# Inverses of the delta rule stored to HBM by groups of four tiles and loaded back once a tile

## The diff under test

Each group of four inverted tiles is stored to a new HBM buffer, d_m, by four transfers from the lanes once its 15 steps are done; a tile's inverse then comes back in one load of 128 partitions, in place of four. The first loads of k and v, q and p move from b = 5 to b = 7, where the first two inverses are loaded too. GpSimd loads experts 2 to 7 one tile earlier in its program and has its later elimination steps dealt out otherwise. In the last tile ScalarE makes its last high half before the last o_high, and VectorE makes the low half of NC - 2 before the last o_low.

```diff
--- before.py
+++ after.py
@@ -46,7 +46,7 @@
 QT, HS = 4, 4
 LP = 128 // HS
 INVERSE = {2: (0, 3), 3: (3, 8), 4: (8, 13), 5: (13, 20), 6: (20, 25), 7: (25, 30)}
-LATER = {0: (30, 34), 1: (34, 37), 2: (37, 40), 3: (40, 44), 4: (44, 49), 5: (49, 51), 6: (51, 55), 7: (55, 57), 8: (57, 60)}
+LATER = {0: (30, 34), 1: (34, 37), 2: (37, 40), 3: (40, 44), 4: (44, 47), 5: (47, 51), 6: (51, 53), 7: (53, 58), 8: (58, 60)}
 LH = H // HS
 ONE = 1
 WSCALE = 64.0
@@ -89,6 +89,7 @@
         d_n = dram("d_n", (NT, TP, C))
         d_pt = dram("d_pt", (NT, TP, 2 * C))
         d_q = dram("d_q", (NT, TP, C))
+        d_m = dram("d_m", (NT, TP, C))
 
         d_x = dram("d_x", (TP, NT, 2 * C), f16)
         d_b = dram("d_b", (2, E * (HID + C)), f16)
@@ -163,7 +164,7 @@
                              for n in ("ld_kv", "ld_q", "ld_p"))
         ld_m = [ctx.enter_context(nc.semaphore(f"ld_m{v}")) for v in range(RING)]
         end_n, end_p = (ctx.enter_context(nc.semaphore(n)) for n in ("end_n", "end_p"))
-        ln_ld, inverted = ([ctx.enter_context(nc.semaphore(f"{n}{q}")) for q in range(QT)] for n in ("ln_ld", "inverted"))
+        ln_ld, inverted, st_m = ([ctx.enter_context(nc.semaphore(f"{n}{q}")) for q in range(QT)] for n in ("ln_ld", "inverted", "st_m"))
 
         lanes_in = [half[:, first:last, :].rearrange("p e n -> p (e n)")[:, 0:4 * LH * CH * CH].bitcast(f32)
                     .rearrange("p (q i h j) -> p q i h j", q=2, i=CH, h=LH)
@@ -178,13 +179,18 @@
                               d_n[4 * q:4 * q + 4, :, :].rearrange("t (c i) w -> (t c) i w", i=CH)
                               [:, :, g * LH * CH:(g + 1) * LH * CH]).then_inc(ln_ld[q], 16)
 
+        def store_inverse(eng, q):
+
+            eng.wait_ge(inverted[q], 2 * (CH - 1))
+            for g in range(HS):
+                eng.dma_start(d_m[4 * q:4 * q + 4, :, :].rearrange("t (c i) w -> (t c) i w", i=CH)
+                              [:, :, g * LH * CH:(g + 1) * LH * CH],
+                              lane_m[q][LP * g:LP * g + LP, :, :, :].rearrange("p i h j -> p i (h j)")).then_inc(st_m[q], 16)
+
         def load_inverse(eng, c):
 
-            at = c % (NT // QT) * B
-            for g in range(HS):
-                eng.dma_start(mtc[c % RING][:, g * LH:(g + 1) * LH, :].rearrange("p h j -> p (h j)"),
-                              lane_m[c // (NT // QT)][LP * g + at:LP * g + at + B, :, :, :]
-                              .rearrange("p i h j -> p i (h j)")).then_inc(ld_m[c % RING], 16)
+            eng.wait_ge(st_m[c // QT], 16 * HS)
+            eng.dma_start(mtc[c % RING][:, :, :].rearrange("p h j -> p (h j)"), d_m[c, :, :]).then_inc(ld_m[c % RING], 16)
 
         def load_kv(eng, c):
             eng.dma_start(kvt[c % DEEP][:, :, :].rearrange("p h d -> p (h d)"), d_kv[c, :, :]).then_inc(ld_kv[c % DEEP], 16)
@@ -343,16 +349,13 @@
                         if b + 1 < B:
                             store_kvq(b + 1)
                         if b == 5:
+                            store_inverse(sp, 0)
+                        if b == 7:
                             for c in range(DEEP):
+                                load_inverse(sp, c)
                                 load_kv(sp, c)
                                 load_q(sp, c)
                                 load_p(sp, c)
-                        if b == 6:
-                            sp.wait_ge(inverted[0], 2 * (CH - 1))
-                            load_inverse(sp, 0)
-                            load_inverse(sp, 1)
-                        if b == 7:
-                            load_inverse(sp, 2)
                         store_scores(b, 1)
                     sp.wait_ge(s_wo, 16)
                     for u in range(3):
@@ -822,6 +825,8 @@
                         sp.wait_ge(qx_done, c - DEEP + 1)
                         load_q(sp, c)
 
+                    store_inverse(sp, 1)
+                    inverse_in(2)
                     kv_q_in(2)
                     inverse_in(3)
                     for c in range(NC - 2):
@@ -834,10 +839,10 @@
                             sp.wait_ge(end_p, 32)
                         sp.wait_ge(o_done, c + 1)
                         load_p(sp, c + 2)
-                        if c + 4 < NC:
-                            if c + 4 in (2 * QT, 3 * QT):
-                                sp.wait_ge(inverted[(c + 4) // QT], 2 * (CH - 1))
-                            inverse_in(c + 4)
+                        if c and c + 3 < NC:
+                            inverse_in(c + 3)
+                        if c in (4, 8):
+                            store_inverse(sp, c // QT + 1)
                         if c == 1:
                             sp.wait_ge(end_n, 32)
                             load_lanes(sp, QT - 1)
@@ -860,8 +865,8 @@
                         spread(kx[u], kvt[v][:, :, 0:D], kx_done)
                         if c == 0:
                             expert_in(pool, 0)
-                        elif c % 2 == 1 and c >= 5:
-                            expert_in(pool, (c - 1) // 2)
+                        elif c % 2 == 0 and c >= 4:
+                            expert_in(pool, c // 2)
                         for at in range(*LATER.get(c, (0, 0))):
                             eliminate(nc.gpsimd, pool, at)
 
@@ -891,14 +896,14 @@
                     def spread_m(c):
 
                         u, v = c % 2, c % RING
-                        dve.wait_ge(ld_m[v], 16 * HS * (c // RING + 1))
+                        dve.wait_ge(ld_m[v], 16 * (c // RING + 1))
                         if c >= 2:
                             dve.wait_ge(wy_done, c - 1)
                         nc.vector.tensor_tensor(
                             mb[u][:, :, :, :], mtc[v][:, :, :].unsqueeze(2).broadcast_to([128, H, 2, CH]),
                             bp[:, c, :, :].unsqueeze(3).broadcast_to([128, H, 2, CH]), ALU.mult).then_inc(mb_done, 1)
 
-                    def expert_low(i):
+                    def expert_low(i, lo=0, hi=2):
 
                         e, w = i // 2, i // 2 % 2
                         if i == 0:
@@ -910,10 +915,12 @@
                                                            ALU.mult, ALU.subtract).then_inc(fs_lo, 1)
                         else:
                             dve.wait_ge(fs_hi, 4 * e + 4)
-                            nc.vector.scalar_tensor_tensor(w_up[4][0:64, e, :], fcs[w][0:64, HID:2 * HID], WSCALE,
-                                                           w_up[1][0:64, e, :], ALU.mult, ALU.subtract).then_inc(fs_lo, 1)
-                            nc.vector.scalar_tensor_tensor(pjl[:, e, :], pjs[w][:, :], WSCALE, pjh[:, e, :],
-                                                           ALU.mult, ALU.subtract).then_inc(fs_lo, 1)
+                            if lo == 0:
+                                nc.vector.scalar_tensor_tensor(w_up[4][0:64, e, :], fcs[w][0:64, HID:2 * HID], WSCALE,
+                                                               w_up[1][0:64, e, :], ALU.mult, ALU.subtract).then_inc(fs_lo, 1)
+                            if hi == 2:
+                                nc.vector.scalar_tensor_tensor(pjl[:, e, :], pjs[w][:, :], WSCALE, pjh[:, e, :],
+                                                               ALU.mult, ALU.subtract).then_inc(fs_lo, 1)
 
                     def o_low(c):
                         dve.wait_ge(oh_done, c + 1)
@@ -957,8 +964,8 @@
                             expert_low(c - 2)
                         if c:
                             y_in(c - 1)
+                    expert_low(NC - 2)
                     o_low(NC - 1)
-                    expert_low(NC - 2)
                     expert_low(NC - 1)
                     y_in(NC - 1)
                     dve.wait_ge(fs_lo, 3 * E)
@@ -1063,12 +1070,13 @@
                         o_in(c)
                         if c:
                             expert_high(c - 1)
+                        if c == NC - 1:
+                            expert_high(c)
                         if c < 2:
                             expert_in(act, 1, 2 * c, 2 + 3 * c)
                         if c + 1 < NC:
                             q_turned(c + 1)
                     o_high(NC - 1)
-                    expert_high(NC - 1)
 
                 @block.tensor
                 def _(pe):
```

## The program it belongs to

```python
def step(S, inp):                       # one chunk of 16 tokens, for each of 8 images and 12 heads
    qi, ki, vi, bi = inp
    kk = jnp.einsum('bhid,bhjd->bhij', ki, ki)
    T = eye + jnp.where(strict, bi[..., :, None] * kk, 0.0)
    rhs = bi[..., None] * (vi - jnp.einsum('bhcd,bhde->bhce', ki, S))
    U = jax.scipy.linalg.solve_triangular(T, rhs, lower=True)
    qk = jnp.einsum('bhid,bhjd->bhij', qi, ki)
    O = jnp.einsum('bhcd,bhde->bhce', qi, S) + jnp.einsum('bhij,bhje->bhie', jnp.where(incl, qk, 0.0), U)
    return (S + jnp.einsum('bhcd,bhce->bhde', ki, U), O)

x = x + _L0_conv_ref(_ln_c(x), Wq, Wk, Wv, Wb, Wo)     # q, k, v, beta, the scan of step, o @ Wo
t = _to_tokens(x)
t = t + _L0_ffn_ref(_ln_t(t), gate_w, gate_b, w_fc, b_fc, w_proj, b_proj)
x = _from_tokens(t, x)
```

## Baseline

| | |
|---|---|
| time of three runs | 455.25, 450.58, 456.19 us (median 455.25) |
| the profiled execution | 452.09 us, span 450.3 us, mean granted clock 0.833 |
| busy share | PE 75%, DVE 60%, POOL 56%, ACT 40% |
| 106 to 238 us (the scan) | 132 us; PE busy 108.9, POOL 89.0, ACT 74.4, DVE 68.4; clock 0.80 |
| 0 to 106 us | PE busy 69.0, DVE 76.5; clock 0.87 |
| packets | 54191, of which 22207 under 512 B |

### Profiler output for the unedited kernel

One profiled execution on the slowest core, in us unless ns is written; L12 is line 12 of the kernel. 1 busy time (PEld: TensorE's weight loads), 2 busy tenths in 40 slices (PEclk: granted clock), 3 DMA queues, 4 the chain that ended last, 5 costly groups with the idle time before them and its releaser, 6 DMA issues. The chain is left out here.

```text
span 450.3 us, 19804 instructions
## 1 busy us (share of the span) xinstructions
PE 339.6 (75%) x8080; PEld 279.6 (62%) x8080; DVE 272.2 (60%) x656; ACT 182.2 (40%) x442; POOL 250.6 (56%) x369
## 2 busy tenths in 40 slices
PE   0879987534876899799762811699999999999940
PEld 0558765423765777677542611489897888978830
DVE  5779888912123566467656779355676656666540
ACT  3567664632233684787632700123122232222400
POOL 3021398735975799755604500718677777766451
PEclk9989998665556999899955555599999999999985
DMA  7015445654837478887601330334556655665430
GB/s 227 1 54 182 134 151 152 198 149 125 229 84 173 126 200 234 245 259 231 194 7 32 112 144 1 97 114 55 129 139 146 150 111 125 150 151 132 82 36 9
DMA packets 54191, 59.31 MB, mean 132 GB/s; under 512 B 22207, under 2 KB 48349, under 8 KB 53871
## 3 DMA queue, kind: packets, MB, share of 16 engines
q1 hardware_dynamic: 43249, 36.61, 26.9%
q0 software_dynamic: 10288, 20.06, 20.4%
q10 hardware_dynamic: 592, 1.77, 1.3%
HBM read 30.05 MB, written 16.45 MB: 103 GB/s over the span
## 5 line engine op out<-in xcount | busy, mean ns | idle before, releaser
L1723 POOL DMA_INDIRECT out<-yo,give x39 | 66.2, 1697 | 43.0 <-DMA out<-yo,give 24.0
L1707 POOL DMA_INDIRECT row<-d_x,take x39 | 39.2, 1006 | 35.8 <-POOLq L1268 24.2
L1583 PE MATMUL ps<-xs,w_up 128*128 128x256 f16 x384 | 56.8, 277 | 2.1 <-ACT hw L1653 1.6
L1642 ACT ACTIVATE xb<-xs 64x256 f16<-64x256 f16 (+1 forms) x23 | 8.8, 384 | 102.2 <-DVE xs L1664 102.2
L850 POOL TENSOR_SCALAR kx<-kvt,cst 128x192 f32<-128x192 f32 x32 | 32.7, 1033 | 28.0 <-PE ps L1137 16.0
L1583 PEld LDWEIGHTS ps<-xs,w_up 128*128 x384 | 37.3, 98 | 11.0 <-issue 3.9
L1692 DVE TENSOR_TENSOR hl<-hw,hh 128x512 f16<-128x512 f32 (+1 forms) x69 | 42.8, 620 | 2.4
L1700 DVE TENSOR_SCALAR yo<-ps,slot_gate 128x192 f32<-128x192 f32 x39 | 14.8, 414 | 38.9 <-PE ps L1607 38.9
L1653 ACT ACTIVATE hw<-ps 128x512 f32<-128x512 f32 (+1 forms) x69 | 31.4, 515 | 5.3 <-PE ps L1583 5.3
L1607 PE MATMUL ps<-pjh,hh 128*128 x192 | 31.7, 247 | 0.0
L1607 PE MATMUL ps<-pjh,hl 128*128 x192 | 31.5, 246 | 0.0
(11 more groups left out here) (251 smaller groups left out, 945.7 us busy)
## 6 DMA issues: line engine op xcount, KB each, us to landing
own_up<-w_up SPq DMA_DIRECT2D x28, 192.0 KB
pjs<-wproj POOLq DMA_DIRECT2D x7, 576.0 KB, 7.4
d_kv<-kvw SPq DMA_DIRECT2D x8, 384.0 KB, 4.0
d_pt<-w_up SPq DMA_DIRECT2D x16, 192.0 KB, 2.0
kvt<-d_kv SPq DMA_DIRECT2D x16, 192.0 KB, 4.3
pt<-d_pt SPq DMA_DIRECT2D x16, 192.0 KB, 3.9
x_sb<-wfc POOLq DMA_DIRECT2D x8, 384.0 KB, 5.2
fcs<-wfc POOLq DMA_DIRECT2D x6, 384.0 KB
```

The lines of the kernel that those rows point to most:

```text
L1583: last = nc.tensor.matmul(ps[:, NP * u + m // 2, (m % 2) * n:(m % 2 + 1) * n], w[k][:, m * 128:(m + 1) * 128], x, start=(k == 0), stop=(k ...
L1707: nc.gpsimd.indirect_dma_start(row[s % RB][:, half, :], None, d_x.rearrange("p t c -> (p t) c"), bass.IndirectOffsetOnAxis(ap=take[:, at:a ...
L1723: nc.gpsimd.indirect_dma_start(out, bass.IndirectOffsetOnAxis(ap=give[:, at:at + 1], axis=0), yo[s % YB][:, half, :], None, compute_op=ALU ...
```

## A guess before measuring

SyncE's queue was taken to set the pace at the end of the stage before the scan. Terms -3.5 + 0.5 + 1.5 = -1.5 us, and about -1 us more, gave 452.8 us, between 446 and 459.

## Timing with the edit

Run time went up by 2.3%.

| | before | after |
|---|---|---|
| median | 455.72 us (450.58 to 456.4, 4 runs) | 467.29 us (462.06 to 469.97, 4 runs) |
| ratio | | 1.0227, 95% interval 1.0158 to 1.0296 |
| span of the profiled execution | 450.3 us | 466.4 us |
| start of the scan | 106.3 us | 106.1 us |
| the scan, to the first GpSimd work behind it | 135.0 us | 149.8 us |

What follows compares the result with a forecast made beforehand.

Steps and rivals of the forecast that it cites:

- In the stage before the scan SyncE's queue sets the pace; about 3.5 us come off.: End of the stage before the scan: the scores' store no longer waits behind eight inverse loads, about 3.5 us off.
- later first loads: Before the scan: the first loads come later than before and may give 0.5 us back.
- GpSimd pays about 1.5 us in tiles 5 to 9.: Scan, tiles 5 to 9: earlier expert loads hold up elimination steps and the spread of keys, eating slack, about 1.5 us.
- slack: Tiles 5 to 9: the spare time that blocked expert loads were said to eat, at about 1.5 us; no engine named.
- a chance for a gain: Before the scan: shorter TensorE idle time might let its clock rise earlier, making 444 us possible; faster had 0.09.
- No engine waited for an inverse, so one load instead of four shortens nothing in the scan.: Scan: one SyncE load of 0.67 us replaces four of 2.67 us, which frees a queue and shortens nothing.
- the cheaper queue: SyncE's queue: its lower cost, together with the earlier start, was to give about 1 us more.
- The trip through HBM is only short pieces in bursts.: Stores of inverse groups: the three stores carry the same short pieces in bursts; no time was charged.
- In the last tile, nothing.: Last tile: ScalarE's last high half moves earlier, but VectorE still ends with the same 1.34 us of work; no gain.
- The other side: Scan: GpSimd, blocked in expert loads, delays spreads 2 to 3 us in five or six even tiles, 465 us; slower 0.06.

## Afterwards

### Why the prediction was wrong

The forecast was 452.8 us, no change, within 446 to 459. Measured were 467.3 us against 455.7, slower by 2.3% (1.6 to 3.0%).

**The main cause.** GpSimd's program in the scan, above all the loads of experts 2 to 7 issued one tile earlier. The buffer that such a load fills is freed by VectorE's low half of the expert two before, and that does not come any sooner: in both kernels expert 2's loads went out 0.58 us after it, at 153.10 us before and at 153.67 after. GpSimd works its instructions in order, so it stood still in front of the loads, 38.7 us in all where it was 8.7, and the spread of keys of the next tile came late. With GpSimd's program put back and all else of the change kept, the ratio to the kernel before fell from 1.0227 to 1.0042 (0.9976 to 1.0108); with GpSimd's new program alone in the kernel before, the kernel was slower by 1.6% (0.9 to 2.4%), and with the early loads alone by 1.9% (0.7 to 3.2%). Of the 11.6 us between the medians that is 8.4 us one way (1.85% of 456 us) and 7.4 the other; by the medians of all executions it is 7.0 and 6.4. So it is the larger part. Some 4 us may belong to the rest of the change in the scan (inverses asked for three tiles ahead and not four, behind other loads); no run has that part alone.

**"In the stage before the scan SyncE's queue sets the pace; about 3.5 us come off."** Right, and a little too small. From the issue of the store of the first scores of the sixth pair of tiles (b = 5) to the start of the scan it took 77.60 to 106.28 = 28.7 us before and 81.70 to 106.11 = 24.4 us after. The kernels whose inverses go through HBM all took 23.8 to 24.9 us there (five traces), and those with direct loads 28.7 to 29.4 us (five traces). The forecast had 3.5 us, less 0.5 for the later first loads; both are in these 4.3 us and no run parts them. The start of the scan did not show it, because in the profiled execution of the changed kernel that store went out 4.1 us later. Up to there the two programs have the same work in the same order; the first difference is in a load of lanes that kept GpSimd waiting 11.8 us and not 9.7, and over all the traces that store went out between 77.6 and 84.4 us. So this is scatter between executions, and not the change.

**"GpSimd pays about 1.5 us in tiles 5 to 9."** This is the step that failed, by its size. The mechanism was named rightly (the load waits on the same release and now holds up elimination steps and the spread behind it), and so was the place: from tile 5 to tile 10 the scan took 47.2 us instead of 34.7, from tile 10 to tile 15 34.0 instead of 31.8, and the first five tiles took the same. But GpSimd's program cost 7 to 8 us by the ratios, not 1.5. The forecast counted on slack without saying whose. At TensorE there was enough: its product of keys waited only 1.7 us for spreads. The slack that ran out was that of SyncE's queue: the load of k and v needs the buffer that the spread frees, and SyncE waited for it 49.6 us where it had been 15.1.

**What the forecast left out: the clock.** It had TensorE's clock only as a chance for a gain, if it rose earlier before the scan; it did not, the mean from 106 to 142 us is 0.55 in both kernels. What came was a fall. In tiles 5 to 15 the same matmuls kept TensorE busy for 66.8 us at a mean granted clock of 0.81, and before for 59.4 us at 0.97. That is 7.5 of the 14.7 us by which this stretch grew; the other 7.2 are idle time of TensorE. The lower level (0.50) came behind the pauses, the longest of them 5.6 us until 196.6 us, with 0.50 from 194 to 206 us. In all nine traces of kernels with some part of the change the clock of these tiles was 0.67 to 0.88 and they took 72.8 to 89.9 us. So a pause seems to cost more than its own length here. That the pauses caused the fall is read from the order in time; no run held the clock fixed. And the one trace of the kernel before is of one of its shortest executions, so that a part of the difference may be scatter.

**"No engine waited for an inverse, so one load instead of four shortens nothing in the scan."** It was read off the kernel before, where inverses were asked for four tiles ahead. The change asks three tiles ahead, behind the loads of k, v and q and a wait for the output, so the late spread reached the inverse: VectorE waited 17.4 us for inverses where it had waited for none, ahead of the masking of the state that the next tile needs. With only the inverse's load moved ahead of those loads and that wait, GpSimd still stood for 28.6 us in front of its loads, but VectorE's waits for inverses were 4.9 us and the kernel took 460.5 us, ratio 1.0115 (1.0024 to 1.0206). So roughly half of the loss took this way; it is the same loss seen further down the chain, and not a second one to add. Even with GpSimd's program put back there are 6.8 us of such waits, and the scan of that trace took 142.4 us instead of 135.0; that they eat the 4 to 5 us won ahead of the scan would fit the ratio near 1, but it was not isolated. The 1 us that the forecast gave for the cheaper queue is shown by no run.

**"The trip through HBM is only short pieces in bursts."** It costs less than what it replaces at these places in the queue. With the trip left out and the four direct loads put where the one load stands, the kernel took 477.0 us, 1.044 of before, and with the experts' loads put back as well 468.0 us, where the form through HBM took 460.7. To issue, the one load took 0.40 us in the median of the changed kernel's trace (0.38 to 1.67), and the four 2.67 us in the rows of the kernel before. No run has the load through HBM four tiles ahead, at the place of the old ones, so what the trip itself costs there stays open. The Trainium skill (DMA: Bandwidth & Descriptors, section Rules for kernel authors) advises to join many small transfers into one; in the time to issue the traces of this case agree, with the numbers just given.

**"In the last tile, nothing."** Right: from the last transposes of the output to the first GpSimd work of the next stage it took 9.5 us before (231.81 to 241.29) and 9.3 after (246.63 to 255.91).

**The other side.** The strongest way to a slower kernel was put as GpSimd, blocked in expert loads, delaying the spread by 2 to 3 us in five or six tiles, at 465 us. That is nearly what came, and all of "slower" was given 6 in 100. The number is near in part by luck: GpSimd stood for 11.5, 2.3, 0, 10.7, 7.1 and 7.1 us in front of the six loads, and the time was lost through SyncE's queue, the inverses and the clock, which this rival did not name. The rival deserved more weight: GpSimd's waits of 2.9 us in front of three of the loads of the kernel before said that already then the loads came as soon as their buffers were free.

### What to carry to other kernels

A load issued earlier in an in-order program gains nothing when the wait in front of it is for a buffer: look whether the engine already waits there, and if it does, the load belongs behind the work that others need. The Trainium skill (DMA: Bandwidth & Descriptors, section Rules for kernel authors) advises to issue a DMA early and to wait on its semaphore late; this case shows the limit, since here the issue itself has to wait, and expert 2's loads, a tile earlier in the program, went out at 153.67 us where they had gone out at 153.10. When work in one queue is put in a new order, follow what now stands behind its longest wait, even where nobody waited for it in the trace before. And when a change opens pauses of TensorE, read the granted clock behind them before pricing them: here as much was lost in slower matmuls (7.5 us) as in the pauses (7.2).

### What the runs showed of the hardware that was not expected

Executions of the kernel before on one chip lay between 450.0 and 463.8 us (17 runs), and a store early in the program, with the same program ahead of it, went out anywhere between 77.6 and 84.4 us in ten traces. A single pair of profiles differed here by 16.1 us where the medians differed by 11.6. The duration of a stretch between two events of the same execution (23.8 to 24.9 us against 28.7 to 29.4) was a far steadier measure than the time at which it ended. And half of what the scan lost in tiles 5 to 15 was not waiting but TensorE's clock, 0.81 where it had been 0.97.
